# Late ternary weight chunks: group scales and 32 by 32 transposes on VectorE, in place of GpSimd and TensorE

### What does this kernel compute?

```python
def _ternary_weight(w, group_size):              # GROUP = 64
    wb = w.astype(jnp.bfloat16)
    wg = wb.reshape(-1, group_size)
    scale = jnp.clip(jnp.mean(jnp.abs(wg), axis=-1, keepdims=True), 1e-08, None)
    q = jnp.clip(jnp.round(wg / scale), -1.0, 1.0)
    qs = (q * scale).reshape(w.shape).astype(w.dtype)
    ...
w1 = _ternary_weight(W_fc, GROUP)                # 4096 x 1024
h = jnp.square(jax.nn.relu(jnp.einsum('bsd,hd->bsh', x, w1)))   # x: 1024 tokens x 1024
hn = _rms_norm(h)
w2 = _ternary_weight(W_proj, GROUP)              # 1024 x 4096
return jnp.einsum('bsh,dh->bsd', hn, w2)
```

### What was edited?

Chunks 37 to 63 (27 of the 32 chunks of W_proj) are treated in another way. VectorE multiplies by the group scales itself, for chunks 38 to 63 (chunk 37 still has GpSimd's multiplication), and then transposes the chunk in blocks of 32 by 32, from `wb` straight into `turned`. ScalarE multiplies `turned` in place by the factor of each block, in eight instructions as before, but out of SBUF. TensorE transposes none of these chunks. For the blocks to come to lie in the right partitions, each of these chunks is loaded by four DMAs that spread 32 rows each over the four quarters of the partitions, 256 numbers (1 KB) to a piece, and `by_blocks` reads every eighth column. The hidden rows come in another order: chunk c of W_fc takes every eighth row of a block of 1024 rows, and the chunks 32 to 36 of W_proj, which TensorE still transposes, are read with a column stride of eight.

```diff
+        TURNED_HERE = made_in(HB) - 1            # 37
+        BLOCK = 32
+        QUAD = P // BLOCK
+        def wf_loads(c):
+            late = max(0, (c - TURNED_HERE) // 2 + 1)
+            return 16 * (c // 2 + 1) + 16 * (QUAD - 1) * late
+        def by_blocks(c):
+            return wb[c % 3][:, :].rearrange("p (a n k) -> p k a n", a=QUAD, k=KD)
+        def columns(c, m):
+            return wb[c % 3][:, :].rearrange("p (n k) -> p k n", k=KD)[:, m]
...
 # GpSimd
-                if made is not None and made < CHUNKS:
+                if made is not None and made <= TURNED_HERE:
                     scale_ternary(made, made % 2)
...
 # TensorE
-                turned_in[c] = transpose_group([wb[c % 3][:, m * P:(m + 1) * P] for m in range(KD)], identb,
-                                               lambda t: t[:, :].bitcast(BF16))
+                turned_in[c] = transpose_group([wb[c % 3][:, m * P:(m + 1) * P] if c < HB else columns(c, m)
+                                                for m in range(KD)], identb, lambda t: t[:, :].bitcast(BF16))
...
 # second_pass
-                    if i % 4 == 3:
-                        ternary_transposes(made_in(c + i // 4) - 1)
...
 # SyncE's queue, load_wf
-                load_w(wf[c % 2][:, :], rows_of(w1, c) if c < HB else
-                       w2[cols(2 * d2 + q % 2), q // 2 * D:(q // 2 + 1) * D], wf_in[c % 2])
+                if c < HB:
+                    rows = w1.rearrange("(q n k) d -> q k n d", q=Q, k=KD)[c // KD, c % KD]
+                    sp.dma_start(wf[c % 2][:, :], rows).then_inc(wf_in[c % 2], 16)
+                elif c < TURNED_HERE:
+                    load_w(wf[c % 2][:, :], w2[cols(2 * d2 + q % 2), q // 2 * D:(q // 2 + 1) * D], wf_in[c % 2])
+                else:
+                    for b in range(QUAD):
+                        row = (2 * d2 + q % 2) * P + b * BLOCK
+                        part = w2[row:row + BLOCK, q // 2 * D:(q // 2 + 1) * D].rearrange("o (a f) -> a o f", a=QUAD)
+                        load_w(wf[c % 2][:, cols(b, D // QUAD)], part, wf_in[c % 2])
...
 # SyncE's queue, keep_ternary
+                if c < TURNED_HERE:
+                    b, n = turned_in[c]
+                    sp.wait_ge(tr_free[b], n)
+                else:
+                    sp.wait_ge(tern_weighed, c - TURNED_HERE + 1)
...
 # ScalarE, in the second product in place of take_ternary
+            def weigh_ternary(c):
+                if c >= CHUNKS:
+                    return
+                act.wait_ge(tern_turned, c - TURNED_HERE + 1)
+                for k in range(KD):
+                    blk = (c - HB) % Q * KD + k
+                    last = nc.scalar.activation(turned[c % 2][:, k, :], turned[c % 2][:, k, :], ACT.Copy,
+                                                scale=up2[:, blk:blk + 1])
+                last.then_inc(tern_weighed, 1)
...
 # VectorE, at the end of quantise
+                if c > TURNED_HERE:
+                    dve.wait_ge(tern_ratio, c + 1)
+                    nc.vector.tensor_tensor(w, w, gscale[u][:, :].unsqueeze(2).to_broadcast([P, GR, GROUP]),
+                                            ALU.mult).then_inc(tern_ready, 1)
...
 # VectorE, second product
+            def turn_ternary(c):
+                if c >= CHUNKS:
+                    return
+                dve.wait_ge(tern_ready, c + 1)
+                dve.wait_ge(tern_stored[c % 2], 16 * (c // 2))
+                nc.vector.transpose(turned[c % 2][:, :, :].rearrange("p k (a n) -> p k a n", a=QUAD),
+                                    by_blocks(c)).then_inc(tern_turned, 1)
...
             for c in range(HB, CHUNKS):
                 j, q = divmod(c - HB, 2 * Q)
                 made = made_in(c)
+                turn_ternary(made - 1)
                 if made < CHUNKS:
                     quantise(made, made % 2, False)
```

More of the change, by code:

```diff
@@ L254, in perceiver_layer @@
         ternT_used = sem("ternT_used")
+        tern_turned, tern_weighed = sem("tern_turned"), sem("tern_weighed")
         tr_full = [sem(f"tr_full{b}") for b in range(2)]
@@ L1019, in keep_ternary @@
                     return
-                b, n = turned_in[c]
-                sp.wait_ge(tr_free[b], n)
+                if c < TURNED_HERE:
[3 more added lines that the diff above has]
+                    sp.wait_ge(tern_weighed, c - TURNED_HERE + 1)
                 load_w(tern_kept[c], turned[c % 2][:, :, :].rearrange("p k n -> p (k n)"), tern_stored[c % 2])
@@ L1322, in to_bf16 @@
                     return
-                act.wait_ge(wf_in[c % 2], 16 * (c // 2 + 1))
+                act.wait_ge(wf_in[c % 2], wf_loads(c))
                 nc.scalar.activation(wb[c % 3][:, :], wf[c % 2][:, :], ACT.Copy).then_inc(wb_ready, 1)
@@ L1480, in _ @@
                 to_bf16(made + 1)
-                take_ternary(made - 1)
+                weigh_ternary(made - 1)
                 if c == HB + 4:
```

### Where does the old version spend its time?

How to read it: one execution, slowest core, us unless ns; L and a number is a source line. 1 busy time by engine, 2 the same in 40 slices (tenths; PEclk the granted TensorE clock), 3 DMA queues, 4 the chain that set the end, 5 groups by cost and what they waited for, 6 DMA issues and landing times.

```text
span 992.8 us, 20672 instructions
## 1 busy us (share of the span) xinstructions
PE 976.2 (98%) x8762; PEld 693.2 (70%) x8762; DVE 682.8 (69%) x1137; ACT 517.8 (52%) x892; POOL 264.4 (27%) x136
## 2 busy tenths in 40 slices
PE   7999999899999999999999999999999999999998
PEld 6666666588985555589885444444447999999987
DVE  6636553744474999869988999999977664565501
ACT  4777766321224455532328787788887434434410
POOL 2100000000028011001244556556665322322200
PEclk9999999999999999999999999999999999999999
DMA  9335331211112432232334334334235545546431
GB/s 283 110 133 193 122 113 50 85 44 44 44 43 81 123 100 84 77 106 86 96 139 181 111 123 138 130 107 125 96 122 187 183 136 192 184 146 214 133 112 43
DMA packets 66555, 119.56 MB, mean 120 GB/s; under 512 B 5728, under 2 KB 35424, under 8 KB 66336
## 3 DMA queue, kind: packets, MB, share of 16 engines
q1 hardware_dynamic: 66464, 118.25, 36.5%
HBM read 92.80 MB, written 25.17 MB: 119 GB/s over the span
## 4 chain that ended last, share of the span: by engine, by line
PE 88%; DVE 7%; issue 3%; ACT 1%; POOL 1%; DMA 0%; DVEq 0%; SPq 0%; POOLq 0%
PE pj L905 23%; PE pj L854 22%; PE pj L446 19%; PE pj L678 11%; PE tr L413 6%; PE pj L488 2%; PE sc L536 2%; PE sc L510 2%; DVE xs L1830 1%; PE sc L433 1%; DVE wb L1781 1%; DVE gsum L1778 1%; POOL xnat L355 1%; DVE stats L1836 1%; DMA xs<-in_x 0%
## 5 line engine op out<-in xcount | busy, mean ns | idle before, releaser
L905 PE MATMUL pj<-ternP,hsplit 128*128 128x256 bf16 x2048 | 228.2, 273 | 0.0
L378 POOL TENSOR_TENSOR wb<-wb,gscale 128x1024 bf16<-128x1024 bf16 x64 | 124.1, 1938 | 372.0 <-DVE wb L1783 372.0
L905 PEld LDWEIGHTS pj<-ternP,hsplit 128*128 128x128 f16 x2048 | 199.1, 98 | 22.7
L678 PE MATMUL pj<-owt,ot_hi 128*128 128x256 f16 x1024 | 169.8, 273 | 0.6 <-DVE xs L1830 0.6
L854 PE MATMUL pj<-xf_lo,ternP 128*128 128x512 f16 x512 | 155.1, 380 | 0.0
L854 PE MATMUL pj<-xf_hi,ternP 128*128 128x512 f16 x512 | 155.0, 379 | 0.0
L446 PE MATMUL pj<-xt_hi,wboth 128*128 128x512 f16 x512 | 148.2, 380 | 0.8 <-DVE xt_lo L1506 0.6
L678 PE MATMUL pj<-owt,ot_lo 128*128 128x256 f16 x512 | 139.7, 273 | 0.0
L1339 ACT ACTIVATE turned<-tr,up 128x128 bf16<-128x128 bf16 x256 | 69.3, 382 | 98.8 <-PE tr L413 98.8
L1778 DVE TENSOR_REDUCE gsum<-wb 128x16 f32<-128x1024 bf16 x64 | 77.6, 1213 | 45.9 <-ACT wb L1324 45.7
L678 PEld LDWEIGHTS pj<-owt,ot_hi 128*128 128x128 f16 x1024 | 99.1, 98 | 12.6 <-issue 0.6
(11 more groups left out here) (186 smaller groups left out, 1347.7 us busy)
## 6 DMA issues: line engine op xcount, KB each, us to landing
wf<-in_L_ffn_W_fc SPq DMA_DIRECT2D x32, 512.0 KB, 3.9
ternary_kept<-turned SPq DMA_DIRECT2D x64, 256.0 KB, 2.0
ternP<-ternary_kept SPq DMA_DIRECT2D x64, 256.0 KB, 2.9
wf<-in_L_ffn_W_proj SPq DMA_DIRECT2D x32, 512.0 KB, 4.7
scan<-in_L_attn_w_qkv SPq DMA_DIRECT2D x9, 512.0 KB, 5.3
xs<-in_x SPq DMA_DIRECT2D x8, 512.0 KB, 11.4
wnat<-in_L_xattn_Wq SPq DMA_DIRECT2D x8, 512.0 KB, 3.7
scan<-in_L_xattn_Wout SPq DMA_DIRECT2D x8, 512.0 KB, 6.1
```

What stands on the lines that cost most here:

```text
L378: nc.gpsimd.tensor_tensor(part, part, gscale[u][:, :].unsqueeze(2).to_broadcast([P, GR, GROUP]), ALU.mult).then_inc(tern_ready, 1)
L678: last = nc.tensor.matmul(part, ot[op][:, k, i * P:(i + 1) * P], owt[pair][:, :, wp, k, :], start=(k == 0 and op == wp and i % 2 == 0), st ...
L905: last = nc.tensor.matmul(pj[s][n][:, (i % 2) * WIDE:(i % 2 + 1) * WIDE], hsplit[:, blk, part, i * P:(i + 1) * P], ternP[c // 2 % 2][:, :, ...
```

### How long did it take before?

| | before |
|---|---|
| time, median of 3 runs (lowest to highest) | 995.01 us (994.61 to 995.04) |
| the profiled execution's own time | 994.81 us |
| span of the profile | 992.8 us |
| busy: TensorE / VectorE / ScalarE / GpSimd | 976.2 / 682.8 / 517.8 / 264.4 us |
| granted TensorE clock, mean | 0.998 |
| 752 to 855 us (start of the second product): TensorE / VectorE / ScalarE / GpSimd busy | 103.00 / 61.98 / 47.88 / 31.86 us |
| 752 to 855 us: DMA share | 0.53 |

### What was predicted before the run?

The prediction took TensorE alone to bound the second product, with VectorE at 6.4 us a chunk beside TensorE's 6.99. Removing 27 x 0.44 = 11.9 us of transposes, and nothing else from the path, gave 983.3 us, range 981.5 to 989.

### What happened to the run time?

Change in run time: +0.86%.

| | before | after |
|---|---|---|
| median (lowest to highest), us | 994.92 (994.61 to 995.04) | 1002.97 (1001.41 to 1006.33) |
| ratio to before, 95% interval | | 1.0086 (1.0059 to 1.0113) |
| the profiled execution's own time / its span, us | 994.81 / 992.8 | 1001.41 / 999.6 |
| busy over the span: TensorE / VectorE / ScalarE / GpSimd, us | 976.2 / 682.8 / 517.8 / 264.4 | 968.9 / 761.4 / 524.6 / 214.3 |

The account below looks back on a forecast made before the run.

Parts of the forecast that it names:

- What TensorE gains: Second product, TensorE's chain: one chunk's transposes cost 0.44 us, and 27 of them go, 11.9 us in all.
- The scales on VectorE: VectorE's work per late chunk: multiplying by the scales adds 1.27 us, like the broadcast multiplication of 1.22 us.
- The transpose: VectorE's work per late chunk: about 1.25 us if it streams 1024 elements as fast; 6.4 us a chunk in all.
- main risk: VectorE's strided transpose takes 3 us, a chunk 8.2 us, and the kernel ends near 1013 us; chance of slower 0.11.
- 16 us of slack for VectorE at the last chunk: Last chunk turned near 939 us, some 9 us for factor, store and load; TensorE wants it near 964 us.
- A load may take two steps of TensorE, 14 us, before it matters: Loads of late W_proj chunks: two steps, 14 us, stand for a landing of 4.7 us, lengthened by smaller pieces.
- Smaller pieces lengthen a landing: The four loads' smaller pieces should lengthen a landing of 4.7 us; no size given for the lengthening.

### Why was the prediction wrong?

The main cause: two loops that feed TensorE became longer than TensorE's own work, each by itself. VectorE needs 59.5 to 60.4 us for the eight chunks of a column pass and its additions, beside 55.9 us of matmuls; and the load of a chunk in 1 KB pieces, with what must follow it before the next may be issued, takes 15.4 us for two chunks beside TensorE's 14.0. With both undone (one load of 4 KB rows for each chunk, and a transpose that reads densely) the kernel took 982.90 us against 1002.97; with the load alone undone 996.16, with the transpose alone 1001.12. So the gain on TensorE is worth 12.0 us, and the two loops took 20.1 us back. The kernels with one load or a dense read put the late chunks together wrongly, so they show what the loops cost and are no version to use.

- *What TensorE gains, 27 chunks' transposes of 0.44 us, 11.9 us.* Right. With one load a chunk and a dense read, where nothing else held TensorE, the time was 982.90 us against 994.90 before, 12.0 less.
- *The scales on VectorE, 1.27 us.* Right: 1.23 us and a gap of 0.03.
- *The transpose, about 1.25 us.* This term was mis-sized: 2.02 us. The 1.25 us are the price of a dense read of the same 1024 elements a partition (measured 1.245 us); the change reads every eighth column, which costs 0.78 us more. That makes 7.09 us a chunk instead of 6.4, and with 3.4 us of additions a pass of 60 us. With one load a chunk and the strided read, VectorE's work alone made the chain that ended last, and the kernel took 996.16 us. The Trainium skill ("Vector Engine (DVE) Microarchitecture Reference", section 3.8) has the transposing array sustain one element a cycle in each lane. The trace agrees in so far as the dense transpose of 1024 elements, 1.245 us, took as long as the multiplication of 1024 elements by the scales, 1.23 us; the strided read, 2.02 us, did not keep that pace. "VectorE: DVE Perf Modes" of the Trainium skill (The three transpose paths) gives 311 ns for 128 x 128 in bf16; from that, eight blocks are an estimate of 2.49 us, and neither of the measured durations is that long. The prediction did name the transpose as its main risk and saw that VectorE was to be held against TensorE's 6.99 us; it priced it at 3 us and 1013 us, and the 2.02 us lie between. That the kernel did become slower doesn't bear this risk out alone: with the dense read, 1.245 us a transpose, it still took 1001.12 us.
- *16 us of slack for VectorE at the last chunk.* This failed too. The sum was made for the last chunk alone; with the measured 7.1 us it gives 758.4 + 1.3 + 26 x 7.1 + 10.6 + 2 = 957 us and, with 9 us for factor, store and load, 966, only 2 us after the 964 at which TensorE wants the chunk. With one load a chunk, the strided read in place of the dense one cost 996.16 - 982.90 = 13.3 us, so most of the price of the mis-sized transpose lay outside this sum. In VectorE's order the additions to the residual stand behind a chunk's transpose and `quantise`, so VectorE's lag reaches TensorE at each pass's start, through the PSUM banks, before it reaches the last chunk. With the additions put first and the loads left in small pieces the kernel took 999.2 us: the waits then moved to the ring of chunks.
- *A load may take two steps of TensorE, 14 us, before it matters.* Wrong, and the step that hid the second loop. A buffer does stand free that long, but the queue works in order. SyncE issues the load of chunk c + 2 only after it has stored an earlier chunk; that waits for ScalarE's factor, and in ScalarE's order the factor stands behind the conversion of a chunk whose load must have landed. The chain shows the loop: a load of 6.9 to 10.0 us after its last issue, the conversion 1.06 us, the factor 2.35 us, then 3.1 to 5.1 us for the store and the next issues. From 763.31 to 917.42 us it went round ten times, 15.4 us each, for two chunks, where TensorE takes 14.0. With the former landing of 4.7 us it would take about 10 us (an estimate from the same pieces, with one issue in place of four). With the dense read alone it still went round every 15.4 us, from 763.57 to 918.09 us, and the kernel took 1001.12 us. With the multiplication given back to GpSimd, VectorE had spare time, and the kernel still took 1003.29 us, with ScalarE waiting 105.9 us for loads.
- *Smaller pieces lengthen a landing.* They did, and the prediction gave it no price. That it is the layout of the pieces and not the number of issues is shown: four loads of 32 whole rows took 996.32 us, one load 996.16 us. With almost only the 1 KB loads under way the core moved 97 GB/s at a DMA share of 0.27. That is the work of 4.3 of the 16 DMA engines, at 22 GB/s each, while with whole rows it was 10.2 engines on average, at 19 GB/s each (191 GB/s, share 0.64). So the loads were slow because few engines worked on them, and not because a 1 KB piece goes slowly. "DMA: Bandwidth & Descriptors" of the Trainium skill (Specifications) puts the least size for the full rate at 512 bytes. The trace agrees as far as it goes: between 840 and 841 us, with packets of 1 KB alone, 269 GB/s went through.
- *The clock.* Not in the prediction. After a stop of 4 us at 818 us the granted clock was 0.50 up to 827.5 us, and 512 matmuls took 58.95 us in place of 56. This stop was thus paid nearly twice; behind the shorter stops of the same kernel, 0.88 to 2.73 us, the granted clock was 1.00.

What stays open: why so few DMA engines work on the loads in 1 KB pieces. Piece size and order were changed together: in the slow loads the outermost dimension of each transfer is 4 (the quarters of a row), in the fast ones 32 or 128 (whole rows), and no run has 1 KB pieces in another order. Also open is how much of VectorE's part is the place of the additions, as they were never put first together with one load a chunk. And how the 20.1 us divide between the two loops can't be said with one number, since each hides the other: the load alone gives back 6.8 us, the transpose alone 1.85 us, which is not clear of noise, and both 20.1.

### What carries over to other kernels?

When work moves to an engine whose time per step is near that of the bottleneck, price it with the access pattern it will have, and compare the sum over a whole period (here a column pass, additions included), not the last item alone. A buffer that is free is not a load that is issued: follow the in-order queue through every wait that stands ahead of the issue, and compare the whole round with the time that the bottleneck gives it. If undoing the likeliest suspect changes nothing, undo two together before dropping either; with two loops of nearly the same length, undoing either one shows little or nothing.

### What did the runs show of the hardware?

- The 32 by 32 transpose of 128 x 1024 bf16 on VectorE: 2.02 us when the source is read with a step of eight elements, 1.245 us when it is read densely; the destination was dense both times.
- Loads as four DMAs of 128 KB, each with 1 KB pieces over all partitions and 4 as the outermost dimension, moved 97 GB/s at a DMA share of 0.27 when almost nothing else was under way: the work of 4.3 of 16 engines, 22 GB/s each. Windows of some 4 us around a load of 4 KB rows showed 191 to 199 GB/s at 0.64 to 0.67, 19 GB/s for each of 10 to 11 engines. Packets of 1 KB with other transfers beside the loads reached 269 GB/s at 0.87.
- A small VectorE operation of 0.17 us (`gscale<-gsum`) took longer while GpSimd was at work, in the kernel before: 0.84 us at 764.24 beside the multiplication by the scales (763.15 to 765.04), and 1.08 us at 759.52 beside GpSimd's sum of squares (758.21 to 760.57). In the kernel after it took 0.17 to 0.18 us from 764 us on, where GpSimd had nothing to do.
